# Second attention: the first set's pieces ahead of the second chunk's parts, its maxima's rows ahead of that chunk's stores

## The chip, the cores and the metric

The kernel runs as one program on the eight cores of one Trainium2 chip. There are two sequences, and four cores work on each: all four compute the whole sequence up to the last block, and from the last block's queries on each has its own quarter. The cores exchange nothing. The time of a run is that of the slowest core, in device microseconds (us).

## What is computed

Four transformer blocks follow one another on a sequence of 1024 tokens with 128 features. Each has an attention-like part and a feed-forward part, both behind a layernorm with modulation. The change lies in the attention of the third block (in the program: A2, the "second attention"), a causal softmax attention with 16 heads of 8 features and an ALiBi bias:

```python
qkv = jnp.einsum('ble,fe->blf', x, w_in)
q, k, v = jnp.split(qkv, 3, axis=-1)
scores = jnp.einsum('bhqd,bhkd->bhqk', q, k) * scale
scores = scores + alibi_bias(H, L)[None]        # -inf above the diagonal
attn = jax.nn.softmax(scores, axis=-1)
ctx = jnp.einsum('bhqk,bhkd->bhqd', attn, v)
```

The part ahead of it is the second block's mixture of experts (its last products are lines 949 and 960), the part behind it the third block's projection and its experts.

## The kernel before, in words

Each engine has its own stream of instructions, written out by hand, and engines wait for one another on semaphores. TensorE (`pe`) does products and transposes into the eight banks of `ps`, VectorE (`dve`) and ScalarE (`act`) read them, GpSimd (`pool`) does small work, and SP (`sp`) issues nearly all DMAs, one after another in the order of its stream; where SP waits, everything behind it waits too.

**Chunks and parts.** The 1024 tokens are handled in two chunks of 512. `queries_and_keys(c)` makes queries and keys of chunk `c` in banks 4 and 5 (line 969). To have float32 precision out of bf16 products, each of these four units (0 and 1: queries and keys of chunk 0; 2 and 3: of chunk 1) is split into three bf16 parts: the first by ScalarE (line 1128), then on VectorE the rest that it leaves (line 1361, the last reader of the bank), the second part as a cast of the rest (line 1364), and the third by a subtraction (line 1365). `store(unit)` sends the parts to memory in three DMAs (line 478), and when all six stores of a chunk have landed (`stores_done`), SP issues `load`, which brings them back, spread by head, into `qs` and `ks` (lines 488 and 496). Chunk 0 comes back in four pairs of halves under the names `a2_ld0` and `a2_ld1`, chunk 1 in four DMAs under `a2_ld2`.

**Pieces, maxima, scores.** The work is cut in eight sets: four heads by one chunk of queries each; the first three sets are of chunk 0, then come four of chunk 1, and the last of chunk 0 again. For a set, TensorE makes eight (or sixteen) *pieces* (line 697 and, on the diagonal, the mask, line 681): query-key products of which VectorE takes the row maxima (line 1376). The negated maxima of a set (line 1382) are turned by TensorE (line 707), copied by ScalarE (line 1161), split into three bf16 parts by GpSimd (lines 560 to 566), and written as three rows into `qs` by `maxima_transfers` (line 549, three DMAs). Then the *scores* (line 722) can be made, with the maxima already subtracted; ScalarE takes exponentials (line 1172) and TensorE weights the values (line 740). Pieces and scores share three pairs of banks, 0 to 5; a table from a planner (`plan_rows`) says in which order TensorE takes them. Fourteen pieces come ahead of the first score. Pieces 0 to 7 are the first set; piece 24 is the first of the fourth set and the first that waits for `a2_ld2`.

**Around the change.** TensorE makes the eight value products (line 652), one for 128 tokens, after the second chunk's queries and keys and before `attention_products`. Before its first piece TensorE waits until all values are copied (`att_v`) and until VectorE has made all four rests (`att_rest`), since the pieces overwrite banks 4 and 5. ScalarE copies the values (line 1143) before it starts on `exponentials`, where it takes the first set's turned maxima and then waits for all stores of the attention (`stores_done(act, a)`), because the exponentials overwrite the parts.

## Time and profile before

| | |
|---|---|
| time, median of 3 runs | 588.96 us (584.74 to 591.06) |
| the profiled execution | 579.41 us, span of its slowest core 577.6 us |
| spans of the eight cores | 569.1 to 577.6 us |
| busy, core 7: TensorE matmul, VectorE, ScalarE | 84%, 66%, 42% |
| chain that ended last, shares | TensorE 57%, VectorE 22%, ScalarE 10%, DMA 3% |

The profile is one execution, read on core 7, the slowest. Times are microseconds from the start of that core's span, so moments of different cores cannot be set against each other, only distances. A row of the timeline has the start, the time covered, the engine (PE is TensorE, PEld its weight load, DVE VectorE, ACT ScalarE, POOL GpSimd, SPq a DMA issued by SP), the line in the kernel, the operation, output and input, and how often. In brackets stands the idle time of the engine before it and what ended that. "x16" for eight float32 products is no error: each is recorded as two passes.

### The profile page before, as it was taken

Reading aid. Unit: us, or ns where it says so; the run is one execution under the profiler, and the core shown is the slowest. Engines: PE = TensorE matmul, PEld = TensorE weight load, DVE = VectorE, ACT = ScalarE, POOL = GpSimd, SP = SyncE. Lnnn points to the kernel's source line nnn. Section 1 sums busy time; section 2 is a strip of 40 time slices with the busy share of each in tenths; the row PEclk is TensorE's granted clock in tenths of the full one; section 3 lists DMA queues with packets and bytes.
Section 4 is the critical chain, followed back from the end, with each engine's and each line's share of the span. In section 5 each row is a group of like instructions: output and inputs, shape, how many; then the busy total and the mean of one; then the engine's idle time right before and its main releaser. Section 6 shows DMA issues by size and latency. Waiting matters only on the chain.

```text
span 577.6 us, 9332 instructions; the slowest of 8 cores (569.1 to 577.6 us)
## 1 busy us (share of the span) xinstructions
PE 485.7 (84%) x3690; PEld 249.2 (43%) x3690; DVE 382.6 (66%) x779; ACT 243.7 (42%) x369; POOL 56.6 (10%) x100
## 2 busy tenths in 40 slices
PE   2947878789966888999998899999967759999976
PEld 2446555477353344334344654444433312333335
DVE  3798874764658788878520465546688898889503
ACT  3540432330221355676764222222223207788852
POOL 1031111110000100000000100000202001001100
PEclk9967899999976799999977889999998967999998
DMA  7500002926186500000000634000048531000000
GB/s 224 150 1 0 1 1 54 249 82 113 36 201 169 71 2 4 2 3 3 3 3 3 231 90 167 0 0 1 1 145 155 182 60 25 2 2 3 2 2 9
DMA packets 25521, 35.41 MB, mean 61 GB/s; under 512 B 2926, under 2 KB 20022, under 8 KB 25198
## 3 DMA queue, kind: packets, MB, share of 16 engines
q1 hardware_dynamic: 25190, 34.36, 23.7%
q8 instruction: 29, 0.48, 0.4%
q10 hardware_dynamic: 288, 0.46, 0.3%
q14 instruction: 14, 0.11, 0.1%
HBM read 27.39 MB, written 7.27 MB: 60 GB/s over the span
## 4 chain that ended last, share of the span: by engine, by line
PE 57%; DVE 22%; ACT 10%; issue 5%; DMA 3%; POOL 2%; SPq 1%; ACTq 0%; DVEq 0%
PE ps L740 10%; DVE mcol L1376 6%; ACT work L1172 6%; PE ps L722 5%; PE ps L997 5%; PE ps L1017 5%; PE ps L1019 5%; PE ps L697 4%; PE ps L752 3%; DVE stats L1437 2%; DVE xn L1448 2%; PE ps L949 2%; PE ps L642 2%; DMA ks<-kd 2%; PE ps L681 2%
## 5 line engine op out<-in xcount | busy, mean ns | idle before, releaser
L1376 DVE TENSOR_REDUCE mcol<-ps 128x2 f32<-128x1024 f32 (+3 forms) x160 | 164.5, 1062 | 34.8 <-PE ps L681 16.6
L1172 ACT ACTIVATE work<-ps 128x1024 f32<-128x1024 f32 (+3 forms) x160 | 141.6, 899 | 75.6 <-PE ps L681 40.0
L740 PE MATMUL ps<-work 128*32 128x256 f32 (+2 forms) x1216 | 93.7, 384 | 5.0 <-ACT xn L1154 4.5
L697 PE MATMUL ps<-ks,qs 48*128 48x512 bf16 (+4 forms) x320 | 60.8, 380 | 14.2 <-DVE mcol L1376 8.4
L722 PE MATMUL ps<-qs,ks 51*128 51x256 bf16 (+2 forms) x448 | 60.8, 316 | 4.0 <-DVE w L1832 1.8
L1885 POOL TENSOR_TENSOR rstd<-var,mhalf 128x4 f32<-128x4 f32 (+1 forms) x21 | 21.6, 1031 | 239.4 <-DVE var L1443 198.3
L722 PEld LDWEIGHTS ps<-qs,ks 51*128 51x128 bf16 (+1 forms) x448 | 16.9, 95 | 64.0 <-issue 39.5
L1316 ACT ACTIVATE work<-ps 128x512 f32<-128x512 f32 x32 | 18.9, 598 | 57.2 <-PE ps L1017 57.1
L1751 DVE TENSOR_TENSOR work<-work,ps 128x512 f32<-128x512 f32 x32 | 21.9, 686 | 29.8 <-PE ps L1019 26.6
L642 PE MATMUL ps<-ident 128*128 128x128 f32 x310 | 41.3, 295 | 0.0
L642 PEld LDWEIGHTS ps<-ident 128*128 128x128 f32 x310 | 40.4, 212 | 1.8 <-issue 1.7
L740 PEld LDWEIGHTS ps<-work 128*32 128x32 f32 x1216 | 25.2, 110 | 35.3 <-issue 22.6
L681 PE MATMUL ps<-half 64*128 64x128 bf16 x512 | 38.2, 233 | 0.9 <-issue 0.9
L997 PE MATMUL ps<-work,w 128*128 128x512 f32 x64 | 33.1, 599 | 2.6 <-DVE work L1762 2.6
L1017 PE MATMUL ps<-hT,w 128*128 128x512 f32 x64 | 33.7, 608 | 0.0
L1019 PE MATMUL ps<-hT,w 128*128 128x512 f32 x64 | 33.5, 606 | 0.0
L1187 ACT ACTIVATE hT<-ps,mod 128x512 f32<-128x512 f32 x14 | 10.8, 781 | 53.2 <-PE ps L786 44.6
L697 PEld LDWEIGHTS ps<-ks,qs 51*128 51x128 bf16 (+1 forms) x320 | 16.5, 97 | 38.0 <-DVE mcol L1376 14.8
L786 PE MATMUL ps<-ident,xn 128*128 128x128 f32 x72 | 12.9, 305 | 21.1 <-DVE xn L1448 20.9
L681 PEld LDWEIGHTS ps<-half 64*128 64x128 bf16 x512 | 26.0, 103 | 9.1 <-issue 3.2
L1396 DVE RECIPROCAL rz<-ps 128x16 f32<-128x16 f32 (+1 forms) x16 | 3.7, 230 | 39.5 <-PE ps L752 39.4
L560 POOL CAST mpart<-mturned 16x128 bf16<-16x128 f32 (+1 forms) x16 | 4.5, 279 | 215.0 <-issue 157.7
(262 smaller groups left out, 617.6 us busy)
## 6 DMA issues: line engine op xcount, KB each, us to landing
work<-gates SPq DMA_DIRECT2D x22, 256.0 KB, 6.5
work<-in_vpad SPq DMA_DIRECT2D x2, 2048.0 KB, 14.1
w<-in_w SPq DMA_DIRECT2D x1, 3072.0 KB, 24.9
kd<-work SPq DMA_DIRECT2D x6, 384.0 KB, 3.1
ks<-kd SPq DMA_DIRECT2D x6, 384.0 KB, 9.2
kd<-work SPq DMA_DIRECT2D x6, 256.0 KB, 3.2
ks<-kd SPq DMA_DIRECT2D x8, 192.0 KB, 4.8
work<-in_wmod SPq DMA_DIRECT2D x1, 1152.0 KB
```

The lines of the kernel that those rows point to most:

```text
L642: pe.matmul(ps[:, bank, 0:P], ident[:], ident[:], start=True, stop=True)
L681: last = pe.matmul(ps[:, 2 * buffer + half, at:at + P], ident16[rows, other, :], mask16[rows, which, other, :], start=False, stop=other == 1)
L697: last = pe.matmul(ps[:, 2 * a.buffer[use] + half, 0:keys], q_stack(a, qt // a.otiles)[rows, at, qt % a.otiles * P:(qt % a.otiles + 1) * P ...
L722: last = pe.matmul(ps[:, 2 * a.buffer[use] + half, j * a.qwidth + f:(j + 1) * a.qwidth], ks[rows, at, (kt + j) * P:(kt + j + 1) * P], q_st ...
L740: last = pe.matmul(ps[row:row + STRIP, AV_BANK, lo:hi], v[:, unit // a.maps, kt + j, sl], pslots[:, k % PSLOTS, sl % HALVES, j * a.qwidth ...
L997: pe.matmul(ps[:, c % 2, :], w(2, "w3")[:, m * C:(m + 1) * C], arr(8)[:, (k % 2) * CH:(k % 2 + 1) * CH], start=(m == 0), stop=(m == 2 * E ...
L1017: pe.matmul(ps[:, 4 + 2 * (m % 2), :], w(2, "w1")[:, m * P:(m + 1) * P], h_chunk(c), start=True, stop=True).then_inc(s("h1_mm"), 1)
L1019: pe.matmul(ps[:, 5 + 2 * (m % 2), :], w(2, "w2")[:, m * P:(m + 1) * P], h_chunk(c), start=True, stop=True).then_inc(s("h2_mm"), 1)
L1172: act.activation(pslots[:, k % PSLOTS, :, f:CH], ps[:, buffer:buffer + 2, f:CH], ACT.Exp).then_inc(s(n + "_exp"), 1)
L1376: dve.tensor_reduce(columns[:, i % 2, :, duo, qt % a.otiles, pc], ps[:, buffer:buffer + 2, 0:keys], AX.X, ALU.max).then_inc(s(n + "_mx"), 1)
L1751: dve.tensor_tensor(product, arr(9)[:, (k % 2) * CH:(k % 2 + 1) * CH], ps[:, 5 + 2 * (m % 2), :], ALU.mult).then_inc(s("swiglu"), 1)
L1885: pool.tensor_tensor(rstd[:, tiles], var[:, tiles], mhalf[:, tiles], ALU.pow).then_inc(s("rstd"), 1)
```

## The change

Four things move, all in the second attention; the third attention's order stays what it was.

- VectorE makes only the rests of units 2 and 3 before the pieces. The cast and the subtraction of unit 2 follow behind piece 7, those of unit 3 behind piece 9 (`unit_rest` and `rest_parts` are the two halves of the old `other_parts`).
- TensorE makes value product `t` behind piece `t`. They use two banks (6 and 7) instead of four, and the wait for all copied values stands behind piece 8.
- SP issues the three rows of the first set's maxima before the six stores of chunk 1 instead of behind them. The loads of chunk 1 still follow when those stores have landed.
- TensorE's wait for the values ahead of the first piece is gone.

```diff
--- before.py
+++ after.py
@@ -412,7 +412,7 @@
 
 
         def v_bank(a, t):
-            return ((6, 7, 2, 3) if a.causal else (6, 7, 4, 5))[t % 4]
+            return 6 + t % 2 if a.causal else (6, 7, 4, 5)[t % 4]
 
         def v_made(a, t, h):
             return ps[:, v_bank(a, t), h * C:(h + 1) * C].rearrange("p (g n d) -> p g n d", g=a.groups, d=HD)
@@ -503,11 +503,11 @@
             if a.causal:
 
                 for c in range(NCH):
+                    if c == 1:
+
+                        maxima_transfers(sp, a, 0)
                     for unit in range(2 * c, 2 * c + 2):
                         store(unit)
-                    if c == 1:
-
-                        maxima_transfers(sp, a, 0)
                     stores_done(sp, a, c)
                     if c == 0:
                         load(0, 0, 2 * DUOS, c, tok(c), "a2_ld0")
@@ -641,15 +641,11 @@
             for _ in range(count):
                 pe.matmul(ps[:, bank, 0:P], ident[:], ident[:], start=True, stop=True)
 
-        def value_products(pe, a, values_in, wv, width, beside={}):
-
-            for t in range(NT):
-                if t in beside:
-                    beside[t]()
-                if t >= 4:
-
-                    pe.wait_ge(s("att_v"), a.after("v") + t - 3)
-                pe.matmul(ps[:, v_bank(a, t), 0:width], values_in(t), wv, start=True, stop=True).then_inc(s("att_vmm"), 1)
+        def value_product(pe, a, t, values_in, wv, width):
+            banks = 2 if a.causal else 4
+            if t >= banks:
+                pe.wait_ge(s("att_v"), a.after("v") + t - banks + 1)
+            pe.matmul(ps[:, v_bank(a, t), 0:width], values_in, wv, start=True, stop=True).then_inc(s("att_vmm"), 1)
 
         def attention_products(pe, a, amid={}):
 
@@ -755,9 +751,10 @@
 
             pe.wait_ge(s(n + "_ones"), 16 * (6 if a.causal else 4))
 
-            pe.wait_ge(s("att_v"), a.after("v") + NT)
             if a.causal:
                 pe.wait_ge(s("att_rest"), part_units(a))
+            else:
+                pe.wait_ge(s("att_v"), a.after("v") + NT)
             row_work = {"piece": piece, "max": turn_max, "out": turn_out}
             for kind, x in a.rows_before:
                 row_work[kind](x)
@@ -972,9 +969,15 @@
 
             layernorm("a2", range(1, NCH))
             queries_and_keys(1)
-            value_products(pe, A2, lambda t: hF[:, t * P:(t + 1) * P], w(2, "v"), C)
             pe.wait_ge(s("ld_const"), 64)
-            attention_products(pe, A2)
+
+            def value(t):
+                value_product(pe, A2, t, hF[:, t * P:(t + 1) * P], w(2, "v"), C)
+
+            def all_values():
+                pe.wait_ge(s("att_v"), NT)
+
+            attention_products(pe, A2, {**{t: lambda t=t: value(t) for t in range(NT)}, A2.last_piece[0] + 1: all_values})
             pe.wait_ge(s("a2_oread"), len(A2.ends))
             for c in range(NCH):
                 for t in range(TPC):
@@ -1079,7 +1082,10 @@
 
             def front_read():
                 pe.wait_ge(s("front_made"), 6)
-            value_products(pe, A3, lambda t: hT[:, 1 + t * P:1 + (t + 1) * P], w(3, "v"), 2 * C, {4: front_scores})
+            for t in range(NT):
+                if t == 4:
+                    front_scores()
+                value_product(pe, A3, t, hT[:, 1 + t * P:1 + (t + 1) * P], w(3, "v"), 2 * C)
             front_turn()
             pe.wait_ge(s("front_made"), 4)
             last0 = A3.last_piece[0]
@@ -1353,16 +1359,23 @@
             act.wait_ge(s("cm_mm"), 2)
             act.activation(arr(0)[:, 0:OWN], ps[:, 5, 0:OWN], ACT.Sigmoid).then_inc(s("cm_r"), 1)
 
-        def other_parts(dve, link, a, unit, src, scale, width):
-
-            n = a.name
+        def unit_rest(dve, a, unit, src, scale, width):
+
             ring, left = ring_of(a, unit), rest(a, unit)[:, 0:width]
             dve.wait_ge(s("att_p1"), a.after("p1") + unit + 1)
             dve.scalar_tensor_tensor(out=left, in0=src, scalar=scale, in1=ring[:, 0, 0:width], op0=ALU.mult, op1=ALU.subtract
                                      ).then_inc(s("att_rest"), 1)
+
+        def rest_parts(dve, link, a, unit, width):
+
+            ring, left = ring_of(a, unit), rest(a, unit)[:, 0:width]
             dve.wait_ge(s("att_rest"), a.after("rest") + unit + 1)
             link(dve.tensor_copy(ring[:, 1, 0:width], left))
             dve.tensor_tensor(ring[:, 2, 0:width], left, ring[:, 1, 0:width], ALU.subtract).then_inc(s("att_parts"), 1)
+
+        def other_parts(dve, link, a, unit, src, scale, width):
+            unit_rest(dve, a, unit, src, scale, width)
+            rest_parts(dve, link, a, unit, width)
 
         def maxima(dve, link, a, amid={}):
 
@@ -1703,8 +1716,10 @@
             x_stats("a2", "b1", 1)
             ln_normalize("a2", 1, token)
             dve.wait_ge(s("ld_const"), 64)
-            chunk_parts(1)
-            maxima(dve, link, A2)
+
+            for n in range(2, 4):
+                unit_rest(dve, A2, n, ps[:, 4 + n % 2, :], HD ** -0.5 if n % 2 == 0 else 1.0, CH)
+            maxima(dve, link, A2, {A2.last_piece[0] + 2 * (n - 2): lambda n=n: rest_parts(dve, link, A2, n, CH) for n in range(2, 4)})
 
             layernorm("b2", "a2")
             dve.wait_ge(s("router_mm"), 2)
```

How the instructions stand: the line numbers in these rows are those of each kernel's own file, so one line can have two numbers (697 and 693 are the pieces, 681 and 677 the mask, 652 and 648 the value products, 1361 and 1366 the rest, 1364 and 1373 the cast, 1365 and 1374 the subtraction, 1376 and 1389 the maxima).

TensorE at the start of the second attention, before: queries and keys of chunk 1, eight value products, then pieces.

```order
L969 MATMUL ps<-hT,w 128x512 x2
L652 MATMUL ps<-w,hT 128x128 x8
L697 MATMUL ps<-ks,qs 128x128 x2
L681 MATMUL ps<-half 128x128 x4
L697 MATMUL ps<-ks,qs 128x128 x2
L681 MATMUL ps<-half 128x128 x4
```

TensorE there after the change:

```order
L966 MATMUL ps<-hT,w 128x512 x2
L693 MATMUL ps<-ks,qs 128x128 x2
L677 MATMUL ps<-half 128x128 x4
L648 MATMUL ps<-w,hT 128x128
L693 MATMUL ps<-ks,qs 128x128 x2
L677 MATMUL ps<-half 128x128 x4
L648 MATMUL ps<-w,hT 128x128
L693 MATMUL ps<-ks,qs 128x256 x2
L677 MATMUL ps<-half 128x128 x4
```

A value product now stands behind each of the first eight pieces.

VectorE at the same place, before:

```order
L1361 SCALAR_TENSOR_TENSOR work<-ps,work 128x512
L1364 CAST work<-work 128x512
L1365 TENSOR_TENSOR work<-work 128x512
L1361 SCALAR_TENSOR_TENSOR work<-ps,work 128x512
L1364 CAST work<-work 128x512
L1365 TENSOR_TENSOR work<-work 128x512
L1376 TENSOR_REDUCE mcol<-ps 128x2 x8
L1382 TENSOR_REDUCE negm<-mcol 128x16
```

and after the change:

```order
L1366 SCALAR_TENSOR_TENSOR work<-ps,work 128x512 x2
L1389 TENSOR_REDUCE mcol<-ps 128x2 x8
L1395 TENSOR_REDUCE negm<-mcol 128x16
L1373 CAST work<-work 128x512
L1374 TENSOR_TENSOR work<-work 128x512
L1389 TENSOR_REDUCE mcol<-ps 128x2 x2
L1373 CAST work<-work 128x512
L1374 TENSOR_TENSOR work<-work 128x512
L1389 TENSOR_REDUCE mcol<-ps 128x2 x6
L1395 TENSOR_REDUCE negm<-mcol 128x16
```

Both rests now stand together, and the first set's eight reductions and the negated maxima come before any cast.

SP's stream from chunk 0's last loads to chunk 1's loads, as a difference (line 549: the maxima's rows; 478: stores; 488 and 496: loads).

```order
@@ -34,4 +34,5 @@
 L488 DMA qs<-qd 48x4x512 x2
 L496 DMA ks<-kd 48x4x512 x2
+L549 DMA qs<-mpart 2x8x128 x3
 L478 DMA qd<-work 128x3x512
 L478 DMA qd<-work 128x2x512
@@ -40,5 +41,4 @@
 L478 DMA kd<-work 128x2x512
 L478 DMA kd<-work 128x512
-L549 DMA qs<-mpart 2x8x128 x3
 L488 DMA qs<-qd 48x8x512 x2
 L496 DMA ks<-kd 48x8x512 x2
```

The three rows of the maxima moved ahead of the six stores; the loads stay behind the stores.

## Rows read from the trace of the kernel before

**Rows 1.** the cores' spans and mean granted TensorE clock, cores 1 and 7.

```profile
core 1: 577.4 us, clock 0.910
...
core 7: 577.6 us, clock 0.914
```

**Rows 2.** the chain of waits, core 7: start us, us, what.

```profile
169.94 2.82 PE ps L652 x16
...
173.67 5.96 DVE mcol L1376 x8
179.65 0.18 DVE negm L1382
...
184.83 11.49 DMA ks<-kd
196.36 0.45 PE ps L697 x4
```

**Rows 3.** timeline, core 7: start us, us, engine, line, operation, tiles, times, idle before.

```profile
170.77 0.68 DVE L1361 SCALAR_TENSOR_TENSOR work<-ps,work 128x512 f32<-128x512 f32 x1
...
171.94 0.69 DVE L1365 TENSOR_TENSOR work<-work 128x512 bf16<-128x512 f32 x1
...
184.91 1.02 ACT L1172 ACTIVATE work<-ps 128x1024 f32<-128x1024 f32 x1 [4.35 <-PE ps L681]
...
195.03 0.23 PE L722 MATMUL ps<-qs,ks 54*128 54x128 bf16 x2
```

**Rows 4.** line 496 from 166.9 to 167.3, core 7: both loads of chunk 0's keys.

```profile
L496 SPq DMA_DIRECT2D ks<-kd x2: 441/441/441, 166.5 to 167.0; - x2
...
DMA to landing us min/median/max: 4.4/4.6/4.9
```

**Rows 5.** SP's issues in the timeline, core 7.

```profile
158.57 1.55 SPq L478 DMA_DIRECT2D qd<-work  x3
...
165.65 0.82 SPq L488 DMA_DIRECT2D qs<-qd  x2
...
170.87 1.61 SPq L478 DMA_DIRECT2D qd<-work  x3
172.66 1.73 SPq L478 DMA_DIRECT2D kd<-work  x3
...
182.88 1.26 SPq L488 DMA_DIRECT2D qs<-qd  x2
```

**Rows 6.** line 478 at 174.0, core 7, and all such stores by median.

```profile
L478 SPq DMA_DIRECT2D kd<-work x1: 537/537/537, 173.9 to 173.9; - x1
...
DMA to landing us min/median/max: 6.2/6.2/6.2
...
kd<-work SPq DMA_DIRECT2D x6, 128.0 KB, 3.1
```

**Rows 7.** core 1: timeline, and line 496 at 187.0, the chunk's last load.

```profile
181.52 0.17 DVE L1382 TENSOR_REDUCE negm<-mcol 128x16 f32<-128x16 f32 x1
...
L496 SPq DMA_DIRECT2D ks<-kd x1: 602/602/602, 186.7 to 186.7; - x1
...
DMA to landing us min/median/max: 9.9/9.9/9.9
...
196.97 0.38 PE L697 MATMUL ps<-ks,qs 51*128 51x512 bf16 x2
...
214.81 0.19 DVE L1382 TENSOR_REDUCE negm<-mcol 128x16 f32<-128x32 f32 x1
```

**Rows 8.** timeline, core 7, the fourth set's negated maxima.

```profile
215.45 0.18 DVE L1382 TENSOR_REDUCE negm<-mcol 128x16 f32<-128x32 f32 x1
```

**Rows 9.** windows, core 7, then core 1: busy us by engine, granted clock, DMA.

```profile
178.90:192.40 13.50, 10.29 (x106) 5.40 (x106) 10.22 (x17) 4.09 (x6) 2.78 (x8) 0.50 0.68 100
...
199.40:202.60 3.20, 3.20 (x34) 1.18 (x28) 2.44 (x3) 1.17 (x2) 0.69 (x2) 0.50 0.00 0
...
201.00:217.00 16.00, 13.44 (x205) 6.75 (x203) 14.38 (x18) 9.90 (x16) 2.30 (x7) 1.00 0.01 2
```

## The prediction

> **What bounds the kernel now.** I started with the cores' spans [rows 1]: the slowest are core 7 (577.6 us) and core 1 (577.4), on different dies, at nearly the same granted clock, so whatever happens to both sets the time. All times below are from the start of a core's span, on core 7 unless core 1 is named. Then I read the chain of waits through the start of the second attention [rows 2]. It runs from TensorE's eight value products (2.82 us from 169.94) into eight reductions on VectorE (5.96 us from 173.67, the first set's pieces), the negated maxima at 179.65, the split of the maxima and their transfer, and then into one DMA that takes 11.49 us, the last load of the second chunk's keys. TensorE takes up piece 24, the first that reads the second chunk, at 196.36. The timeline beside it [rows 3] shows that TensorE was done with its work before that piece 0.3 us after 195.03, so it lost about 1.0 us to this load: a transfer out of SP's queue is already just late. The last two things to read are SP's issues [rows 5] and landings [rows 4, 6]. Below, T is the moment of the first negated maxima (179.65; core 1: 181.52 [rows 7]), T' the same moment afterwards.
>
> **The change, part by part.**
>
> (a) *The first piece starts earlier.* TensorE no longer runs 2.82 us of value products ahead of the pieces, and VectorE no longer casts and subtracts. What is left ahead of piece 0 is the second rest, which ends at 171.45 at the latest [rows 3], and the loads of chunk 0, whose last keys land 4.9 us after 167.0, at 171.9 [rows 4]. The attention's first matmul starts 0.4 us before the first reduction, at 173.3. So the gain is at most 173.3 - 171.9 = 1.4 us. The load, not the products, bounds it.
>
> (b) *The value products between the pieces.* Eight products of 2.82 / 8 = 0.35 us now stand in TensorE's queue between pieces that VectorE takes 5.96 / 8 = 0.75 us each to reduce. For the long pieces they hide under the reductions; if that cover is missing (the first, short pieces, and any time at the half clock), they delay the next piece. Bounds: nothing, and all 2.8 us. I take 0.9, about a third, since four of the eight pieces are short. Gain of (a) and (b) together: 1.4 - 0.9 = 0.5 us, between 1.4 and -1.4. T' = T - 0.5.
>
> (c) *The rests' casts and subtractions* go on VectorE behind piece 7 and piece 9. They cost 1.2 us each (from 171.45 to the end of the subtraction at 172.63 [rows 3]). They do not delay the transpose of the maxima, which needs no later reduction, and VectorE was busy for only 10.2 of the 13.5 us behind it [rows 9]. On the path: nothing. If that idle time were not there, they would cost 2.4 us.
>
> (d) *SP's queue.* Before, the six stores of chunk 1 were issued at 170.87 and 172.66 [rows 5]; the last was issued at 173.9 and landed 6.2 us later, at 180.1 [rows 6], under cover of the pieces. SP was then held by the maxima and issued the chunk's loads at 182.88, T + 3.2. Afterwards the maxima's rows go at the same distance from T', and the six stores come only behind them. The stores' issue takes 1.61 + 1.73 = 3.3 us [rows 5], and then SP waits until the last has landed. For stores and wait together the nearest row is chunk 0's own: 158.57 to 165.65, 7.1 us. Chunk 0 had a pause between the queries and the keys that the second chunk no longer has, since both are ready. The lower bound is the issue up to the last store, 2.8 us, plus the median landing of 3.1 us [rows 6]: 5.9. The upper one is what chunk 1 took among the other loads, 170.87 to 180.1: 9.2. I take 6.5, close to chunk 0's. This is the term that decides: 6.5 us that lay beside the pieces now stand alone between maxima and loads.
>
> (e) *The loads themselves* are unchanged. Core 7: 182.88 to 184.83 + 11.49 = 196.3, 13.4 us. Core 1: the last keys were issued at 186.7 and landed 9.9 us later, at 196.6 [rows 7], 15.1 us after its T, so 11.9 us after the first issue. Each core gets its own value, since nothing else used the queue in either case.
> The Trainium skill, "DMA: Bandwidth & Descriptors", section "Anatomy of one DMA", fits a transfer by a fixed 2.0 us plus its bytes at 436 GB/s; for the four loads of 384 KB that is an estimate of 5.6 us. The trace disagrees by a factor of two, so the sum keeps the rows.
>
> (f) *The first exponential.* ScalarE waits for every store of the attention before its first exponential. That wait was over long before 184.91 [rows 3]; now it ends with the stores, at T' + 3.2 + 6.5 = T' + 9.7. From that exponential TensorE needed 195.3 - 184.9 = 10.4 us to be ready for piece 24, which gives T' + 20.1. The loads land at T' + 21.6 (core 1) or T' + 23.1 (core 7), so this second wait is hidden by the first, with 1.5 to 3 us to spare.
>
> (g) *The clock.* After core 7's wait at 196.36 the granted clock was 0.50 from 199.4 to 202.6, TensorE's 1.2 GHz level; core 1, which did not wait, kept 1.00 from 201 to 217 [rows 9]. From piece 24 to the fourth negated maxima core 7 took 215.45 - 196.36 = 19.1 us [rows 8], core 1 214.81 - 196.97 = 17.8 [rows 7]. I take the difference, 1.3 us, as the price of one such stretch. After the change every core waits some 2 us there, so core 1 pays it too; core 7 already does. The Trainium skill, "TensorE: Matmul & The Clock Gate", Part 1, says that the throttled clock is the default and activity lifts it; by that rule too a wait ahead of piece 24 is paid for afterwards.
>
> **Sum.** Core 7: 179.15 + 3.2 + 6.5 + 13.4 = 202.3 instead of 196.4, +5.9: 583.5. Core 1: 181.0 + 3.2 + 6.5 + 11.9 = 202.6 instead of 197.0, +5.6, and 1.3 for the clock: +6.9, 584.3. Behind piece 24 everything is one dependent chain to the end and nothing waits for a fixed time, so I give nothing back. The slowest core goes from 577.6 to 584.3, **+6.7 us**. The profiled execution took 579.41 us, 9.6 below the median of the three runs (588.96; 584.74 to 591.06); it becomes 586.1, and the median 595.7.
>
> **My case, chunk 1 arrives late** (chance 0.75). Its own range: low, a gain of 1.4, stores 5.9, loads 11.9 and no clock give core 1 180.1 + 21.0 = 201.1, +4.1, and the slowest core +3.9: 592.9. High, -1.4, 9.2, 13.4 and 1.3 give core 7 +11.8: 600.8.
>
> **Rival A, the transfers shrink** (0.12). With SP's queue and the DMA engines otherwise empty, stores and loads might take half of what the rows show. For: chunk 1's stores landed in 6.2 us beside other loads and in 3.1 without. Against: the loads took 11.9 to 13.4 us with nothing beside them. Then ScalarE's wait sets piece 24: T' + 3.2 + 5.9 + 10.4 = T' + 19.5, with the full gain on core 1 199.6, +2.6, and the slowest core +2.4: 591.4. The rule quoted under (e) would make it this case.
>
> **Rival B, it comes out faster** (0.04). It needs A's short transfers and, besides, a full clock between the first exponential and piece 24. Today that stretch runs at 0.50 with TensorE busy 10.3 of 13.5 us [rows 9]; at 1.00 the 10.4 us could shrink by up to 4.5. Core 1: 180.1 + 3.2 + 5.9 + 5.9 = 195.1, 1.9 before today's, and the slowest core 2.1 less: 586.9. It decides only where stores and loads together take under 15.4 - 3.2 = 12.2 us; the rows give at least 17.8.
>
> **Rival C, more cold stretches** (0.09). TensorE now idles twice, after the first scores (until T' + 10.7) and before piece 24. If the clock falls for two stretches more than in my sum: + 2.6, and upper-end stores (+2.7): about 601.
>
> **Numbers.** A measurement of this kernel can tell about 1%, 5.9 us. Faster by more than that: 0.03, a case I have not thought of plus a lucky run. Within 1% (up to 594.8): A, most of B, and the lower part of my own case, 0.28: 0.43. Slower: the rest of my case and C, 0.54. The predicted time is 595.7; the range 590.5 to 600.5 leaves out B, half of A and most of C.
>
> **What would show it.** First negated maxima up to 1.4 us earlier; three maxima rows ahead of six stores in SP's issues; loads of chunk 1 issued 9 to 10 us after the first maxima instead of 3.2; the first exponential released by a DMA store, not by TensorE; TensorE waiting for the keys at piece 24 on every core, near 202; granted clock 0.50 after it on core 1 as well. The prediction is wrong if the stores land within 3 us of SP's last issue and the loads within 8, or if pieces after 24 make up the delay.

## The result

The kernel became **slower by 2.2%**: a ratio of 1.0222 (95% interval 1.0116 to 1.0328), 599.57 us as the median of four runs (594.53 to 603.97) against 588.90 (584.74 to 591.06) for the kernel before. The profiled execution took 594.53 us, where before took 579.41. Two of the four runs of the changed kernel were slow ones, in which cores of one die run at a lower clock; the medians take all runs, the ratio only the fast ones. I had predicted 595.7 with a range of 590.5 to 600.5. The side was right, but the size was too small: 6.7 us forecast, against 10.7 between the medians and 13 by the ratio. The median of the four runs lies in the range; by the ratio the time is 588.96 x 1.0222 = 602.0 us, beyond its upper end.

The spans of the eight cores [rows 1 for before] are now 584.6 to 592.7 us, and the slowest is core 4:

```profile
core 1: 586.9 us, clock 0.901
...
core 4: 592.7 us, clock 0.893
...
core 7: 587.2 us, clock 0.898
```

Since the slowest core changes from run to run, I measure stages as distances on every core and give the median of the eight. The start is the matmul of the second chunk's queries. Medians of parts need not add up exactly to the median of the whole.

| distance, us, median over the cores | before | after |
|---|---|---|
| queries and keys to first reduction | 7.32 | 6.66 |
| first reduction to first negated maxima (eight reductions) | 5.98 | 10.66 |
| first maxima to SP's first store of chunk 1 | -8.60 | 3.81 |
| first maxima to SP's first load of chunk 1 | 3.23 | 11.34 |
| first maxima to the first exponential | 5.25 | 11.40 |
| first load to last keys landed | 12.4 | 12.3 |
| last keys landed to fourth negated maxima | 18.1 | 19.3 |
| queries and keys to fourth negated maxima | 46.73 | 60.10 |
| fourth to eighth negated maxima | 80.80 | 81.57 |
| queries and keys to eighth negated maxima | 127.5 | 140.9 |
| eighth negated maxima to the end of the span | 279.0 | 279.0 |

The whole loss, 13.4 us, lies between the queries and the eighth maxima, all of it ahead of the fourth, and nothing behind gives it back. It is 4.0 us up to the first maxima (4.7 in the pieces, less 0.7 of earlier start), 8.1 us of SP before the loads, nothing in the loads, and 1.2 us behind them.

**The pieces.** The timeline of core 4 after the change (start, us, engine, line, operation; in brackets idle time and what ended it), at the first pieces:

```profile
173.80 0.29 PE L693 MATMUL ps<-ks,qs 51*128 51x128 bf16 x2 [2.46 <-DMA ks<-kd]
...
174.24 0.79 PE L648 MATMUL ps<-w,hT 128*128 128x128 f32 x2
174.35 0.43 DVE L1389 TENSOR_REDUCE mcol<-ps 128x2 f32<-128x256 f32 x1 [1.65 <-PE ps L677]
...
175.40 0.80 PE L648 MATMUL ps<-w,hT 128*128 128x128 f32 x2
...
183.64 0.80 PE L648 MATMUL ps<-w,hT 128*128 128x128 f32 x2
183.75 1.23 DVE L1389 TENSOR_REDUCE mcol<-ps 128x2 f32<-128x1024 f32 x1 [0.26 <-PE ps L677]
...
185.01 0.17 DVE L1395 TENSOR_REDUCE negm<-mcol 128x16 f32<-128x16 f32 x1
```

A value product (line 648) takes 0.80 us and not 0.35, and VectorE, which before ran its eight reductions without a gap (5.96 us [rows 2]), waits for TensorE before each one. TensorE itself had waited 2.46 us for chunk 0's keys. The windows of core 4 say why the product is slow (columns: busy time by engine with the count of instructions, granted clock, DMA share, GB/s):

```profile
164.40:174.00 9.60, 4.67 (x14) 1.82 (x14) 2.50 (x6) 1.97 (x3) 0.36 (x1) 0.61 0.74 164
174.00:185.10 11.10, 11.10 (x76) 6.48 (x72) 6.70 (x10) 2.22 (x8) 0.00 (x0) 0.50 0.22 38
185.10:196.40 11.30, 5.02 (x47) 2.31 (x43) 8.25 (x14) 0.27 (x2) 2.03 (x4) 0.50 0.43 142
```

From 174.00 to 185.10 the granted clock is 0.50 although TensorE is busy in all of the 11.10 us. In the kernel before, the same pieces ran at 0.93:

```profile
173.30:179.65 6.35, 3.65 (x60) 1.99 (x60) 5.95 (x9) 0.00 (x0) 0.00 (x0) 0.93 0.99 287
```

(core 7 of before, the same columns). So TensorE came to bound the pieces: 11.1 us of work at half clock against VectorE's 6.70.

**SP and the loads.** The chain of waits of core 4 after the change (start, us, what); its first row is the last load of chunk 0's keys, which piece 0 waits for:

```profile
168.58 5.09 DMA ks<-kd
...
187.46 0.79 POOL mpart L566
188.27 0.51 SPq L549
188.82 0.41 SPq L478
...
191.82 4.50 DMA kd<-work
196.34 0.63 SPq L488
...
198.33 12.89 DMA ks<-kd
211.27 0.72 PE ps L693 x4
```

The stores, which in [rows 5] were issued at 170.87 under the pieces, now stand in the chain between the maxima's rows and the loads, and the loads' 12.89 us follow as before [rows 2]. Both later waits are seen in core 4's timeline:

```profile
196.40 1.02 ACT L1178 ACTIVATE work<-ps 128x1024 f32<-128x1024 f32 x1 [10.48 <-DMA kd<-work]
...
197.48 0.61 PE L718 MATMUL ps<-qs,ks 54*128 54x512 bf16 x2 [5.45 <-ACT work L1178]
...
211.27 0.72 PE L693 MATMUL ps<-ks,qs 51*128 51x512 bf16 x4 [4.54 <-DMA ks<-kd]
```

ScalarE waits for the stores (10.48 us), TensorE for ScalarE, and then again for the keys: 1.25 to 4.5 us on every core, where before five cores had waited at most 1 us and three not at all.

### The profile page after: what moved, and what is told of

Read it like the earlier page. It is cut to its first block, busy times and chain, and to the rows that moved or that the text cites. A ratio compares the mean times of both kernels' runs of the same rounds, so it can differ in the third digit from the quotient of the medians.

```text
span 592.7 us, 9333 instructions; the slowest of 8 cores (584.6 to 592.7 us)
## 1 busy us (share of the span) xinstructions
PE 493.0 (83%) x3690; PEld 251.0 (42%) x3690; DVE 382.9 (65%) x779; ACT 243.6 (41%) x369; POOL 57.4 (10%) x100
## 4 chain that ended last, share of the span: by engine, by line
PE 57%; DVE 20%; ACT 10%; DMA 6%; issue 4%; SPq 2%; POOL 2%; ACTq 0%; DVEq 0%
PE ps L736 10%; ACT work L1178 6%; PE ps L718 5%; PE ps L693 5%; DVE mcol L1389 5%; PE ps L1020 5%; PE ps L1000 5%; PE ps L1022 5%; DMA ks<-kd 3%; PE ps L748 2%; DVE stats L1450 2%; PE ps L642 2%; PE ps L946 2%; DVE xn L1461 2%; PE ps L677 2%
## 5 line engine op out<-in xcount | busy, mean ns | idle before, releaser
L693 PE MATMUL ps<-ks,qs 48*128 48x512 bf16 (+4 forms) x320 | 63.4, 397 | 17.9 <-DMA ks<-kd 7.0
L642 PE MATMUL ps<-ident 128*128 128x128 f32 x310 | 43.0, 303 | 0.0
L642 PEld LDWEIGHTS ps<-ident 128*128 128x128 f32 x310 | 42.1, 220 | 1.8 <-issue 1.7
L1020 PE MATMUL ps<-hT,w 128*128 128x512 f32 x64 | 34.6, 624 | 0.0
L1022 PE MATMUL ps<-hT,w 128*128 128x512 f32 x64 | 33.8, 611 | 0.0
```

The costliest lines, as they stand in the source:

```text
L642: pe.matmul(ps[:, bank, 0:P], ident[:], ident[:], start=True, stop=True)
L693: last = pe.matmul(ps[:, 2 * a.buffer[use] + half, 0:keys], q_stack(a, qt // a.otiles)[rows, at, qt % a.otiles * P:(qt % a.otiles + 1) * P ...
L1020: pe.matmul(ps[:, 4 + 2 * (m % 2), :], w(2, "w1")[:, m * P:(m + 1) * P], h_chunk(c), start=True, stop=True).then_inc(s("h1_mm"), 1)
L1022: pe.matmul(ps[:, 5 + 2 * (m % 2), :], w(2, "w2")[:, m * P:(m + 1) * P], h_chunk(c), start=True, stop=True).then_inc(s("h2_mm"), 1)
```

## Experiments

All three batches were timed against the kernel before on the same chip (589.61, 586.95 and 590.81 us in turn). Distances are medians over the eight cores, as above. Those of the kernel before are of its one trace, whose cores had a mean granted clock of 0.910 to 0.923. In the first batch, the next four kernels, most cores had 0.86 to 0.88, in the kernel before too, and this lengthens distances in which TensorE is the limit. "Neg0" is queries and keys to the first negated maxima (13.29 before), "load" the first maxima to the first load (3.23 before), "total" queries and keys to the fourth negated maxima (46.73 before).

### One part of the change at a time

Theory 1 was that there are two separate causes which add up: the products between the pieces and the order of SP.

**The order of SP alone**, on the kernel before:

```diff
-                    for unit in range(2 * c, 2 * c + 2):
-                        store(unit)
                     if c == 1:
 
                         maxima_transfers(sp, a, 0)
+                    for unit in range(2 * c, 2 * c + 2):
+                        store(unit)
```

> The kernel before, with only SP's order changed: the first maxima's three rows are issued ahead of the six stores of chunk 1. Theory 1 (two separate causes: the stores stand alone between maxima and loads, and the value products stretch the pieces): the first set's reductions still take 6.0 us, SP's loads of chunk 1 are issued about 10 to 11 us after the first negated maxima instead of 3.2, the first exponential is released by a store, and the time from the first to the fourth negated maxima grows from 33.4 to 40 to 42 us; the kernel is 6.5 to 8.5 us slower than before. Theory 2 (one cause: the products between the pieces and the half clock that goes with them; SP's order is covered): at most 1 us slower.

Measured: ratio 1.0147 (1.0114 to 1.0181), 597.86 us. Neg0 13.21, first store at 3.23, load 9.41, total 54.33: +7.6, of which 6.2 are stores and their wait. On cores 2 and 3, the two with a mean clock above 0.9, the total is 54.29 and 53.82, +7.3. SP's issues on core 0:

```profile
187.94 1.90 SPq L549 DMA_DIRECT2D qs<-mpart  x3
189.88 1.59 SPq L478 DMA_DIRECT2D qd<-work  x3
191.52 2.24 SPq L478 DMA_DIRECT2D kd<-work  x3
195.95 0.63 SPq L488 DMA_DIRECT2D qs<-qd  x1
```

**The products alone**, on the kernel before (one behind each of pieces 0 to 7, two banks; VectorE and SP as before):

```diff
-            return ((6, 7, 2, 3) if a.causal else (6, 7, 4, 5))[t % 4]
+            return 6 + t % 2 if a.causal else (6, 7, 4, 5)[t % 4]
...
-            value_products(pe, A2, lambda t: hF[:, t * P:(t + 1) * P], w(2, "v"), C)
...
-            attention_products(pe, A2)
+            attention_products(pe, A2, {**{t: lambda t=t: value(t) for t in range(NT)}, A2.last_piece[0] + 1: all_values})
```

> The kernel before, with only the eight value products moved behind the first eight pieces (with two banks instead of four); VectorE's parts and SP's order are as before. Theory 1: the first set's reductions take 10 to 11 us instead of 6.0 at a granted clock of 0.50, they start at most 1 us earlier, so the first negated maxima come 3.5 to 4.5 us later; what follows them takes 33 to 35 us as before; 3.5 to 5 us slower. Theory 2 (the products are hidden where the stores do not also wait): under 1 us slower.

Measured: ratio 1.0067 (1.0036 to 1.0098), 592.6 us. The reductions take 10.66 us, as in the changed kernel; neg0 17.37, load 3.23, total 52.71: +6.0, 4.1 up to the first maxima and 1.9 behind them. Its windows on core 0 hold the half clock from the queries on:

```profile
166.70:172.90 6.20, 3.75 (x4) 1.17 (x4) 3.22 (x6) 1.19 (x2) 0.00 (x0) 0.50 0.98 177
172.90:184.20 11.30, 11.25 (x76) 6.70 (x76) 6.97 (x10) 2.22 (x8) 0.00 (x0) 0.50 0.69 181
```

The 1.9 us behind the first maxima are not the products'. Behind piece 24, which starts at 198.82 on core 1 and at 204.02 on core 2, core 1 had the full clock and core 2 only 0.81:

```profile
199.00:216.00 17.00, 15.21 (x233) 7.46 (x230) 15.70 (x18) 8.20 (x13) 1.39 (x4) 1.00 0.01 3
204.00:221.00 17.00, 16.05 (x221) 7.60 (x215) 14.88 (x19) 7.62 (x13) 1.39 (x4) 0.81 0.01 3
```

Cores 0 and 1, at 1.00 there, took 33.12 and 33.62 us from the first to the fourth maxima, where the kernel before has 33.45 in the median; the other six, at 0.81 or less, took 35.1 to 37.2. So the products cost about 4.0 us (totals of 50.51 and 50.79 on cores 0 and 1).

**The deferred casts and subtractions alone**, on the kernel before (products ahead, stores ahead of the maxima's rows):

```diff
-            chunk_parts(1)
-            maxima(dve, link, A2)
+            for n in range(2, 4):
+                unit_rest(dve, A2, n, ps[:, 4 + n % 2, :], HD ** -0.5 if n % 2 == 0 else 1.0, CH)
+            maxima(dve, link, A2, {A2.last_piece[0] + 2 * (n - 2): lambda n=n: rest_parts(dve, link, A2, n, CH) for n in range(2, 4)})
```

> The kernel before, with only VectorE's casts and subtractions of units 2 and 3 moved behind pieces 7 and 9; products ahead of the pieces, SP's stores ahead of the maxima's rows, as before. Theory 1: the first negated maxima come when they did (6.0 us of reductions), but the stores can go only 1.2 and 3.3 us after them, and the maxima's rows behind the stores; loads of chunk 1 some 8 us after the first negated maxima instead of 3.2, first exponential 8 to 9.5 us after them: 4 to 6 us slower than before, less than with SP's order changed. Theory 2: the deferred parts cost nothing where the products stay ahead: under 1 us slower.

Measured: ratio 1.0083 (1.0054 to 1.0112), 593.75 us. Pieces 5.98, neg0 13.11, but load 7.38 instead of 3.23, total 52.38. Here the stores stand first in SP's queue and wait for the deferred parts, and the maxima's rows wait behind them (core 0, VectorE, then SP):

```profile
179.27 0.17 DVE L1398 TENSOR_REDUCE negm<-mcol 128x16 f32<-128x16 f32 x1
179.36 0.42 DVE L1376 CAST work<-work 128x512 bf16<-128x512 f32 x1
179.81 0.69 DVE L1377 TENSOR_TENSOR work<-work 128x512 bf16<-128x512 f32 x1
```

```profile
180.53 1.57 SPq L478 DMA_DIRECT2D qd<-work  x3
182.26 2.14 SPq L478 DMA_DIRECT2D kd<-work  x3
184.44 1.72 SPq L549 DMA_DIRECT2D qs<-mpart  x3
186.68 1.27 SPq L488 DMA_DIRECT2D qs<-qd  x2
```

The first store starts 0.03 us after the first subtraction has ended (179.81 + 0.69 = 180.50). With the stores first in the queue, deferring the parts costs 4.2 us before the loads (7.38 instead of 3.23).

**The changed kernel with SP's old order** (the first edit, undone):

```diff
+                    for unit in range(2 * c, 2 * c + 2):
+                        store(unit)
                     if c == 1:
 
                         maxima_transfers(sp, a, 0)
-                    for unit in range(2 * c, 2 * c + 2):
-                        store(unit)
```

> The changed kernel, with SP's order put back: stores of chunk 1 ahead of the maxima's rows. Theory 1: the first negated maxima as in the changed kernel (10.7 us of reductions); the loads of chunk 1 about 8 us after them instead of 11.3, so 2 to 3.5 us faster than the changed kernel, and 9 to 11 us slower than before. Theory 2: no different from the changed kernel, 12 to 14 us slower than before.

Measured: ratio 1.0177 (1.0136 to 1.0219), 599.16 us. Neg0 17.42, load 7.48, total 56.76, against 60.10 for the changed kernel: the order itself is worth 3.3 us in the total while the parts are deferred, and 3.9 up to the first load (all cores of this trace had a mean clock of 0.860 to 0.869, those of the changed kernel 0.893 to 0.907). The interval overlaps the changed kernel's, so in time the two can't be told apart; in distances they can.

The medians of SP alone (+7.6) and products alone (+6.0) make 13.6, and the change has +13.4, but this agreement is luck: part of both is the lower clock of that batch. On the cores with the higher clock the two are +7.3 and +4.0, 11.3 together. Each is there without the other, as theory 1 said, but some 2 us of the change are missing. They belong to the deferred casts and subtractions, as the last experiments show.

### Why the clock stays low in the pieces

Before, the value products filled the time between the keys and piece 0. After, TensorE idles there until chunk 0's keys have landed. Theory 3 says that this idle time leaves the pieces at the half clock. (It was 2.0 to 3.1 us on the eight cores.) Then idle matmuls, put in that gap, should bring it back.

**The products alone, with six idle matmuls ahead of the pieces:**

```diff
+            idle(pe, 7, 6)
             attention_products(pe, A2, {**{t: lambda t=t: value(t) for t in range(NT)}, A2.last_piece[0] + 1: all_values})
```

> The kernel before with the value products behind the first eight pieces, and six idle 128x128 matmuls ahead of piece 0, in the time in which TensorE waits for chunk 0's keys. Theory 3 (the pieces stretched from 6.0 to 10.7 us because TensorE idles before them and keeps the half clock, at which a product takes 0.72 us): with TensorE busy until the keys are there, the clock is at 1.00 when piece 0 starts, as before the change; the first set's reductions take 6.0 to 7.5 us, the first negated maxima come at most 1 us later than in the kernel before, and the kernel is within 1.5 us of it. Theory 4 (the alternation of piece and product is what costs, whatever the clock: each reduction waits for a product as well): the reductions still take 9 us or more, and the kernel stays 3 to 5 us slower than before.

Measured: the reductions take 7.11 us (7.0 to 10.0) instead of 10.66, neg0 14.00, total 47.38, where the kernel without the idle matmuls has 52.71. A product takes 0.49 us instead of 0.80. Windows, core 0:

```profile
167.40:173.70 6.30, 5.99 (x16) 3.76 (x16) 3.35 (x6) 1.19 (x2) 0.00 (x0) 0.56 1.01 171
173.70:181.30 7.60, 6.88 (x76) 4.38 (x76) 6.57 (x10) 2.22 (x8) 0.00 (x0) 1.00 1.06 270
```

The same 76 matmuls now have the full clock. Even so they take 6.88 us, so TensorE is still the slower engine, by a little, and 1.1 us of the pieces' cost stays at the full clock. The time is a miss: ratio 1.0103 (1.0044 to 1.0162), 590.41 us, where the total would give +0.7 us. Part of this is likely the slowest core, which the median over the cores hides. Six cores had 1.00 in the pieces, core 3 had 0.81, and on core 2 the idle matmuls hardly helped:

```profile
177.30:187.30 10.00, 10.00 (x70) 5.87 (x70) 6.58 (x8) 2.22 (x8) 0.00 (x0) 0.53 0.68 193
```

Its reductions took 10.04 us and its total is 53.94, 7.2 above the kernel before, and core 2 is the slowest core of this execution (586.8 us). Why its clock stayed low I have not settled.

**The changed kernel, with the same idle matmuls:**

> The changed kernel, with six idle matmuls ahead of piece 0. Theory 3: the first set's reductions take 6.0 to 7.5 us instead of 10.7, everything behind them as in the changed kernel (loads of chunk 1 about 11 us behind the first negated maxima), so 3 to 5 us faster than the changed kernel and 7 to 9 us slower than before. Theory 4: no different from the changed kernel.

Measured: ratio 1.0169 (1.0086 to 1.0252), 593.73 us; reductions 7.12 us (7.1 to 9.7), neg0 14.30, load 11.16, total 57.80. Of the changed kernel's +4.0 up to the first maxima 3.0 are gone; the SP part stays. The total falls by 2.3 only; behind the first maxima the way to the fourth is 0.4 us longer (43.30 against 42.87). The time, by the ratio 9.9 us above the kernel before, missed the 7 to 9 expected. Here too not all cores got the clock back: five had 1.00 in the pieces, core 5 had 0.81, and cores 2 and 4 had 0.57 and 0.56.

**Half of the products ahead, half between** (on the kernel with the products alone):

```diff
-            attention_products(pe, A2, {**{t: lambda t=t: value(t) for t in range(NT)}, A2.last_piece[0] + 1: all_values})
+            for t in range(4):
+                value(t)
+            attention_products(pe, A2, {**{t: lambda t=t: value(t) for t in range(4, NT)}, A2.last_piece[0] + 1: all_values})
```

> The kernel before, with the first four value products ahead of the pieces, where TensorE waits for chunk 0's keys anyway, and the last four behind pieces 4 to 7 (none behind pieces 0 to 3, and all ahead of the wait for the values). Theory 3: TensorE has no idle time of more than 1 us before piece 0, the clock is 1.00 there, the long pieces cover the products: reductions of 6.0 to 6.6 us that start 0.5 to 1.0 us earlier; first negated maxima 0 to 1 us earlier than before and the kernel 0 to 1 us faster, below what can be told. Theory 4: reductions of 7.5 us or more, 1 us slower.

Measured: ratio 0.9978 (0.9918 to 1.0038), 587.77 us. Neg0 12.56, 0.7 less than before; reductions 5.98 on seven cores, as before, and 6.59 on core 6 (clock 0.62); total 46.51. Four products ahead fill the gap, and four of 0.49 us behind the longer pieces hide under reductions. Windows, core 0:

```profile
166.80:172.75 5.95, 5.79 (x12) 3.17 (x12) 3.02 (x6) 2.03 (x6) 0.00 (x0) 0.53 1.04 175
172.75:179.20 6.45, 5.07 (x68) 3.23 (x68) 6.42 (x10) 1.28 (x5) 0.00 (x0) 1.00 1.12 251
```

It was the best version, so I ran it again:

> The same kernel as e8_four_between once more, since its interval (0.9918 to 1.0038) held both a gain and none. By its profile the first negated maxima come 0.7 us earlier after the queries and keys of chunk 1 than in the kernel before and the fourth 0.2 us; if that is all, the time is 0 to 1 us lower and the ratio between 0.997 and 1.001, with an interval that still holds 1.

Measured: ratio 1.0001 (0.9914 to 1.0088), 588.24 us. Six cores had 0.99 to 1.00 in the pieces; core 0 had 0.50 and took 7.30 us, core 3 had 0.75 and took 6.39. No version here is shown to beat the kernel before; a gain of 0.2 us in the total is too small for this measurement.

Over all traces: with the gap open (the changed kernel, the products alone, SP's old order, and the two kernels of the next sections with the products between) 39 of 40 cores had 0.50 in the pieces and one 0.55. With the gap filled 24 of 32 had 0.99 or 1.00, two 0.81 and six 0.50 to 0.75. So theory 3 holds for most cores; what sets the six apart stays open.

### Does ScalarE's wait matter?

The changed kernel's 10.48 us of waiting on ScalarE look like a cause. Theory 5 is that they are covered by the loads, so that taking them away only makes TensorE wait longer for the keys. The edit splits the wait: chunk 0's stores before the first exponential that overwrites them, chunk 1's later.

```diff
-            stores_done(act, a)
+            if not a.causal:
+                stores_done(act, a)
             for k in range(len(a.rows_beside)):
+                if a.causal and k in (4, 6):
+                    stores_done(act, a, k // 2 - 2)
```

> The changed kernel, with ScalarE's wait for all stores split: none before the first four exponentials, chunk 0's stores before the fifth, chunk 1's before the seventh (these are the first whose output lies where the parts were). Theory 5 (the loads of chunk 1 set piece 24; the wait of the first exponential lies beside them): first exponential 5 to 6 us behind the first negated maxima instead of 11.4, but piece 24 where it was, 23 to 24 us behind them, TensorE waiting some 4 to 8 us for it instead of 2; within 1.5 us of the changed kernel. Theory 6 (ScalarE's wait is the second delay): 3 us or more faster than the changed kernel.

Measured: ratio 1.0162 (1.0085 to 1.0238), 597.61 us. The first exponential comes 5.77 us after the first maxima instead of 11.40; the keys land at 23.56 (23.75), the fourth maxima come at 43.06 (42.87). Core 4's timeline:

```profile
188.06 1.02 ACT L1181 ACTIVATE work<-ps 128x1024 f32<-128x1024 f32 x1 [4.85 <-PE ps L677]
...
205.89 0.72 PE L693 MATMUL ps<-ks,qs 51*128 51x512 bf16 x4 [7.59 <-DMA ks<-kd]
```

The 5.6 us gained by ScalarE come back as TensorE's wait for the keys (7.59 us here). The wait was idle time off the path.

### The rest of the 8.1 us

**The changed kernel, with VectorE's parts ahead of the pieces again:**

```diff
-            for n in range(2, 4):
-                unit_rest(dve, A2, n, ps[:, 4 + n % 2, :], HD ** -0.5 if n % 2 == 0 else 1.0, CH)
-            maxima(dve, link, A2, {A2.last_piece[0] + 2 * (n - 2): lambda n=n: rest_parts(dve, link, A2, n, CH) for n in range(2, 4)})
+            chunk_parts(1)
+            maxima(dve, link, A2)
```

> The changed kernel, with VectorE's casts and subtractions put back ahead of the pieces: value products between the pieces and the maxima's rows ahead of the stores stay. If the casts beside GpSimd's split of the maxima are what moved SP's first store from 3.2 to 3.8 us behind the first negated maxima (GpSimd's four steps took 0.40, 0.42, 0.44 and 0.78 us instead of 0.28, 0.42, 0.28 and 0.42), that store goes at 3.2 again and the steps take their old times; reductions 10.7 us, loads of chunk 1 about 10.5 us behind the negated maxima; 10 to 13 us slower than before. If something in SP's queue moved it, it stays at 3.8.

Measured: ratio 1.0123 (1.0034 to 1.0212), 599.95 us. Neg0 17.03, first store at 3.23 (changed kernel: 3.81), load 9.43 (11.34; some 10.5 expected), total 57.45 (60.10). The time is by the ratio 7.3 us above the kernel before, where 10 to 13 were expected, with a wide interval. The casts and subtractions, moved behind the first maxima, therefore cost 1.9 us on SP's path, and 2.65 in the total. The first 0.6 is seen on GpSimd, which splits the maxima just then. Core 4 of the changed kernel, and then core 4 of this one:

```profile
185.55 0.69 DVE L1374 TENSOR_TENSOR work<-work 128x512 bf16<-128x512 f32 x1
...
185.99 0.40 POOL L560 CAST mpart<-mturned 16x128 bf16<-16x128 f32 x1 [21.23 <-ACT mturned L1167]
...
186.82 0.41 DVE L1373 CAST work<-work 128x512 bf16<-128x512 f32 x1
186.94 0.44 POOL L564 CAST mpart<-mrest 16x128 bf16<-16x128 f32 x1
...
187.27 0.69 DVE L1374 TENSOR_TENSOR work<-work 128x512 bf16<-128x512 f32 x1
...
187.46 0.78 POOL L566 TENSOR_TENSOR mpart<-mrest,mpart 16x128 bf16<-16x128 f32 x1
```

```profile
185.60 0.28 POOL L560 CAST mpart<-mturned 16x128 bf16<-16x128 f32 x1 [21.35 <-ACT mturned L1167]
...
186.80 0.42 POOL L566 TENSOR_TENSOR mpart<-mrest,mpart 16x128 bf16<-16x128 f32 x1
```

GpSimd's four steps take 0.40, 0.42, 0.44 and 0.78 us in the changed kernel, and 0.28, 0.42, 0.28 and 0.42 here: 0.6 us together.

The other 1.3 us lie between the first store and the first load: 7.5 us where the parts are deferred, 6.2 where not. Of this, SP's wait for the last store is 3.3 to 3.7 us on all eight cores of the changed kernel; here and with SP's order alone it is 2.1 to 2.4 us on six cores each and 3.4 to 3.5 on two. Core 0 of the changed kernel, then core 0 of this one:

```profile
SPq L488 <- DMA kd<-work: 3.3, 1, 3.3
```

```profile
SPq L488 <- DMA kd<-work: 2.1, 1, 2.1
```

VectorE's last subtraction ended 0.9 us before the first store (187.27 + 0.69 against 188.82 on core 4), so the stores did not wait for it. In the four traces with the parts deferred and the maxima's rows first, all 32 cores have 7.3 to 7.7 us between first store and first load; in the two with the parts early, 12 of 16 have 6.0 to 6.4. Why the loads go later stays open.

**The changed kernel, with all products ahead of the pieces:**

```diff
-            attention_products(pe, A2, {**{t: lambda t=t: value(t) for t in range(NT)}, A2.last_piece[0] + 1: all_values})
+            for t in range(NT):
+                value(t)
+            all_values()
+            attention_products(pe, A2)
```

> The changed kernel, with the eight value products put back ahead of the pieces; deferred parts and SP's new order stay. By the two causes found (stretched pieces 4 us; stores between maxima and loads 8 us): reductions 6.0 us, first negated maxima when they came before the change, loads of chunk 1 about 11 us behind them, 7 to 10 us slower than before. If the two were not separate, the time would stay where the changed kernel's is, 12 to 14 us slower.

Measured: ratio 1.0185 (1.0085 to 1.0285), 600.9 us. The distances are medians of cores 0 to 3, whose mean clock was 0.893 to 0.922; cores 4 to 7 had 0.865 to 0.867. The reductions are back at 5.98 us, but they start at 8.18, not at 7.32 as before the change, since with two banks each product waits for ScalarE's copy of the one two before it, and piece 0 for the last copy (core 0):

```profile
172.36 3.99 PE L648 MATMUL ps<-w,hT 128*128 128x128 f32 x16
...
176.72 0.23 PE L693 MATMUL ps<-ks,qs 51*128 51x128 bf16 x2 [0.37 <-ACT work L1152]
```

3.99 us for the eight products; with four banks they took 2.65 us on core 0 and 3.03 on core 7 in the same view of the kernel before. Neg0 is 14.16, load 11.32 as in the changed kernel, total 56.91. So the products' place does nothing to SP's part: again the two causes are apart.

## Why the prediction was right or wrong

- **Bound and side.** The chain of waits led through the pieces, the maxima, SP and the last load of the keys, and moving six stores into it made the kernel slower. That held on all eight cores, and with SP's order alone. The forecast was still too small by half, and the time by the ratio (602.0 us) lies above the range, because of (b) and, for a smaller part, (c).
- **(a), right in mechanism, half in size.** The keys of chunk 0 bound the first piece (2.46 us of waiting in the row above). The first reduction came 0.7 us earlier, not 1.4: on core 4 the last of those loads took 5.09 us and not 4.9 [rows 4], piece 0 started 0.13 us behind it (168.58 + 5.09 = 173.67), and the reduction 0.55 us behind the piece, where I had reckoned 0.4.
- **(b), the step that failed.** I took 0.9 us for the products between the pieces, with 2.8 as the upper bound, all eight at 0.35 us. They cost 4.7 us, beyond the bound, so that (a) and (b) together lost 4.0 us where I had a gain of 0.5 and at worst a loss of 1.4. The 0.35 us came from a row [rows 2] of products that follow the queries and keys without a gap. Taken away from there, they leave TensorE idle, the pieces begin at 0.50 and stay there, and at 0.50 a product takes 0.80 us and holds up every reduction. With four products or six idle matmuls in the gap the pieces ran at 1.00 on most cores. Even at 1.00 a product between the pieces takes 0.49 us, not 0.35. My sentence said "any time at the half clock", but step (g) looked for such time only behind piece 24. A product at half clock could have been bounded at twice the row: 5.6 us for eight, which would have held 4.7. The idle matmuls alone took back 3.6 us of it (10.66 to 7.11); the other 1.1 are the products' own, at the full clock.
- **(c), wrong.** I put the deferred casts and subtractions at nothing on the path, and looked for the price on VectorE. VectorE had the time; the price stood on GpSimd (0.6 us) and between the first store and the first load (1.3 us, the reason open), 1.9 us together. It was a term put at nothing after a look at VectorE alone.
- **(d), nearly right.** Six stores and their wait: 6.5 forecast, 6.2 with SP's order alone, 7.5 in the changed kernel, where (c) lengthens them; within the bounds of 5.9 and 9.2. The distance from maxima to stores, 3.2, became 3.8, by (c).
- **(e), right.** 12.4 and 12.3 us for the loads. The Trainium skill, "DMA: Bandwidth & Descriptors", section "Anatomy of one DMA", whose fit is one of DMAs issued from GpSimd, gave the estimate of 5.6. Every core took 11.7 us or more from the first issue to the last landing, before and after, also with nothing else in the queue, so rival A has no support.
- **(f), right.** The split wait changed nothing in the total.
- **(g), mostly right behind piece 24, too narrow.** Behind the landed keys the changed kernel needed 1.2 us more, against 1.3 forecast. Six cores fell to a low clock there and took 18.7 to 19.5 us from piece 24 to the fourth maxima; core 1, for which I had 1.3, lost 0.9. Cores 0 and 7 waited too (1.87 and 1.25 us) but kept 1.00 and took 17.5, so not every core pays for its wait. But the low stretch that cost most stood before the first maxima. The Trainium skill, "TensorE: Matmul & The Clock Gate", Part 1, says that throttled is the default and activity releases it. The kernel with the idle matmuls agrees (1.00 in the pieces behind them on six of eight cores); the changed kernel shows 11.1 us in which TensorE is recorded busy throughout and the clock stays at 0.50, so a row's busy time alone does not tell that the clock will come back.
- **Sum.** For core 1 I had +6.9; it measured +13.5, and the cores' median is +13.4. The gap of 6.5 is 4.5 from (a) and (b) (4.0 instead of -0.5) and 1.9 from (c); (d) was 0.3 too high, and some 0.4 is that core 1 lost 0.4 us less in my sum, since its keys landed ahead of piece 24 (196.6 against 196.97 [rows 7]). "I give nothing back" held: 279.0 us behind the eighth maxima in both kernels.

## What to carry to other kernels

Work that is moved away from the front of a stage also takes its clock with it: before pricing matmuls at their duration in the old place, ask what TensorE does in the gap that they leave, and price them at the half clock too. Stores that a load waits for belong as early in the queue as their data allows; put behind a wait, their whole issue and landing is paid for. And when a long wait shows on an engine, take it away alone before believing in it: ScalarE's 10.5 us were worth nothing.

## What the runs showed of the hardware

- TensorE can be recorded busy for 11.1 us of 11.1 and keep the granted clock 0.50; with six idle float32 products ahead, the same 76 matmuls ran at 1.00 in 6.88 us on core 0, and at full clock on six of the eight cores.
- A float32 product of 128x128 took 0.35 us in the mean of eight in a row, 0.49 between pieces at the clock 1.00, and 0.80 between pieces at 0.50.
- GpSimd's small steps slow down beside VectorE's casts and subtractions in SBUF, from 0.28 and 0.42 us to 0.40 and 0.78, while beside VectorE's reductions out of `ps` they don't. The Trainium skill, "SBUF — State Buffer", section "SBUF: two separate sides", tells of one port pair that the two engines share as an exclusive lock: against a VectorE operation with two SBUF inputs, or in a two-port mode, the one that comes second is blocked until the first has ended. These rows agree: on core 4 the three lengthened steps end at 186.39, 187.38 and 188.24, each 0.15 to 0.28 us behind the end of VectorE's instruction beside it (186.24, 187.23 and 187.96).
- SP's wait for the last of six stores was 2.1 to 2.4 us on some cores and 3.3 to 3.7 on others, for the same stores, in the changed kernel, the one with the parts early and the one with SP's order alone; with the idle matmuls it was 2.7 or 3.2.
- In one execution, of the products alone, cores 0 and 1 had a clock of 1.00 behind piece 24 and cores 2 and 3 of the same die 0.81 or less.
